# Loading and multiplying scan inputs by single units instead of pairs in a Mamba and mixture-of-experts layer

### What is the reference?

```python
x_dbl = xc @ W_xproj.T                       # RK + 2*NS columns, NS = 16
dt = softplus(x_dbl[..., :RK] @ W_dt.T + b_dt)     # DI = 128 channels
Bm, Cm = x_dbl[..., RK:RK + NS], x_dbl[..., RK + NS:]
A = -jnp.exp(A_log)
a = jnp.exp(dt[..., None] * A)               # per channel and state
bx = dt[..., None] * Bm[:, :, None, :] * xc[..., None]
def step(h, inp):
    a_t, b_t, c_t = inp
    h = a_t * h + b_t
    return h, jnp.einsum('bdn,bn->bd', h, c_t)
```

### Which lines change?

The ring `dd` goes from four slots of two units to eight slots of one unit, with the same bytes. Each load fetches one unit's dt and dt*x, so that a partition's contiguous row is 4 KB instead of 8 KB, and waits for the scan of the unit that held the slot. GpSimd multiplies 128x512 at a time, four units ahead, and each scan waits for its own product.

```diff
-SLOTS = 4
-AHEAD = 2
+SLOTS = 8
+AHEAD = 4
-        dd = sb("dd", [P, SLOTS, 2, 2, T])
+        dd = sb("dd", [P, SLOTS, 2, T])
...
-                def load(c, j):
+                def load(c, u):
-                    q, r, _ = group(2 * j)
-                    rows = spill[c % 2, r, :, q:q + 2].rearrange("d q w t -> d (q w t)")
-                    to = dd[:, j % SLOTS].rearrange("p q w t -> p (q w t)")
+                    q, r, _ = group(u)
+                    rows = spill[c % 2, r, :, q].rearrange("d w t -> d (w t)")
+                    to = dd[:, u % SLOTS].rearrange("p w t -> p (w t)")
                     for d0, d1 in ((0, ROWS_A), (ROWS_A, JU)):
-                        part = rows[d0:d1].unsqueeze(0).to_broadcast([NS, d1 - d0, 4 * T])
-                        sp.dma_start(to[NS * d0:NS * d1], part).then_inc(sem[f"load{j % SLOTS}"], 16)
+                        part = rows[d0:d1].unsqueeze(0).to_broadcast([NS, d1 - d0, 2 * T])
+                        sp.dma_start(to[NS * d0:NS * d1], part).then_inc(sem[f"load{u % SLOTS}"], 16)
...
-                        for j in range(SLOTS - 1):
-                            sp.wait_ge(*after("scan", i, (c, 2 * j + 1)))
-                            load(c, j + SLOTS)
...
-                        sp.wait_ge(*after("scan", i, (c, 2 * SLOTS - 1)))
-                        load(c, 2 * SLOTS - 1)
+                    for u in range(SLOTS):
+                        if u == 6:
...
+                                sp.wait_ge(*after("dtx", i, c))
+                                sp.dma_start(spill[cn % 2].rearrange("r d q w t -> q (r d) (w t)"), v2[:].rearrange("p w t -> p (w t)")).then_inc(sem[f"spilt{cn % 2}"], 16)
+                        if on(0, i):
+                            sp.wait_ge(*after("scan", i, (c, u)))
+                            load(c, u + SLOTS)
                     if on(prep(c), i):
                         sp.wait_ge(*after(f"spilt{cn % 2}", i, c))
...
-                        for j in range(SLOTS):
-                            sp.wait_ge(*after("scan", i, (c, 2 * (j + SLOTS) + 1)))
-                            load(cn, j)
+                        for u in range(SLOTS):
+                            sp.wait_ge(*after("scan", i, (c, u + SLOTS)))
+                            load(cn, u)
...
-                    act.wait_ge(*load_after(i, c, u // 2, 1))
+                    act.wait_ge(*load_after(i, c, u, 2))
...
                             dve.wait_ge(*exp_after(i, c, u))
+                            dve.wait_ge(*bx_after(i, c, u))
                             if u % 2 == 0:
-                                dve.wait_ge(*bx_after(i, c, u // 2))
...
-                    at = dd[:, j % SLOTS, :, 1, :]
-                    tt(at, at, bs[:, c % 2, :].unsqueeze(1).to_broadcast([P, 2, T]), ALU.mult).then_inc(sem["bx"], 1)
+                    at = dd[:, u % SLOTS, 1, :]
+                    tt(at, at, bs[:, c % 2, :], ALU.mult).then_inc(sem["bx"], 1)
...
-                        if u % 2 == 0:
-                            j = u // 2 + AHEAD
+                        if u + AHEAD < UNITS:
+                            if on(0, i):
+                                drive(c, u + AHEAD)
+                        elif on(0 if c + 1 < CH else -1, i):
+                            drive((c + 1) % CH, u + AHEAD - UNITS)
```

More of the change, by code:

```diff
@@ L80 @@
 PAIRS = UNITS // 2
-SLOTS = 4
-AHEAD = 2
+SLOTS = 8
+AHEAD = 4
 _two = [((c, j), 0) for c in range(CH) for j in range(PAIRS)]
-_ahead = [((c, j), 0) for c in range(CH) for j in range(PAIRS) if c or j >= AHEAD] + [((0, j), -1) for j in range(AHEAD)]
+_ahead = [((c, u), 0) for c in range(CH) for u in range(UNITS) if c or u >= AHEAD] + [((0, u), -1) for u in range(AHEAD)]
 _exp = [((c, u), 0) for c in range(CH) for u in range(UNITS) if c or u >= 2] + [((0, u), -1) for u in range(2)]
@@ L283, in exp_after, with bx_after, load_after @@
             return after("exp", i, (c, u), back=1 if c == 0 and u < 2 else 0)
[L285 to L291, removed]
+        def bx_after(i, c, u):
+            return after("bx", i, (c, u), back=1 if c == 0 and u < AHEAD else 0)
+        def load_after(i, c, u, early):
+            return after(f"load{u % SLOTS}", i, (c, u), back=1 if c == 0 and early <= u < SLOTS else 0)
         def rounds(eng, one):
@@ L332, in load @@
                     for d0, d1 in ((0, ROWS_A), (ROWS_A, JU)):
-                        part = rows[d0:d1].unsqueeze(0).to_broadcast([NS, d1 - d0, 4 * T])
-                        sp.dma_start(to[NS * d0:NS * d1], part).then_inc(sem[f"load{j % SLOTS}"], 16)
+                        part = rows[d0:d1].unsqueeze(0).to_broadcast([NS, d1 - d0, 2 * T])
+                        sp.dma_start(to[NS * d0:NS * d1], part).then_inc(sem[f"load{u % SLOTS}"], 16)
                 for c in range(CH):
                     cn = (c + 1) % CH
-                    if on(0, i):
-                        for j in range(SLOTS - 1):
-                            sp.wait_ge(*after("scan", i, (c, 2 * j + 1)))
-                            load(c, j + SLOTS)
@@ L342, in one @@
[L342 to L347, removed]
-                        sp.wait_ge(*after("scan", i, (c, 2 * SLOTS - 1)))
-                        load(c, 2 * SLOTS - 1)
+                    for u in range(SLOTS):
+                        if u == 6:
+                            if c == 2:
+                                store(1)
+                            if on(prep(c), i):
+                                sp.wait_ge(*after("dtx", i, c))
[3 more added lines that the diff above has]
+                            load(c, u + SLOTS)
@@ L597, in exp @@
                 def exp(c, u):
-                    act.wait_ge(*load_after(i, c, u // 2, 1))
-                    f(pa[:, u % 4, :], dd[:, u // 2 % SLOTS, u % 2, 0, :], ACT.Exp, scale=col("A", group(u)[2])).then_inc(sem["exp"], 1)
+                    act.wait_ge(*load_after(i, c, u, 2))
+                    f(pa[:, u % 4, :], dd[:, u % SLOTS, 0, :], ACT.Exp, scale=col("A", group(u)[2])).then_inc(sem["exp"], 1)
                 for c in range(CH):
@@ L822, in one @@
                             dve.wait_ge(*exp_after(i, c, u))
+                            dve.wait_ge(*bx_after(i, c, u))
                             if u % 2 == 0:
-                                dve.wait_ge(*bx_after(i, c, u // 2))
                                 tail = (c, u // 2) == (CH - 1, PAIRS - 1)
                                 dve.wait_ge(*after("saved", i, (c, u // 2), back=0 if tail else 1))
-                            nc.vector.tensor_tensor_scan(pa[:, u % 4, :], pa[:, u % 4, :], dd[:, u // 2 % SLOTS, u % 2, 1, :],
+                            nc.vector.tensor_tensor_scan(pa[:, u % 4, :], pa[:, u % 4, :], dd[:, u % SLOTS, 1, :],
                                                          state_at(i % PER_IMAGE, n), ALU.mult, ALU.add).then_inc(sem["scan"], 1)
@@ L982, in one, with drive @@
             def one(i):
[L983 to L988, removed]
-                    at = dd[:, j % SLOTS, :, 1, :]
-                    tt(at, at, bs[:, c % 2, :].unsqueeze(1).to_broadcast([P, 2, T]), ALU.mult).then_inc(sem["bx"], 1)
+                def drive(c, u):
+                    if u == 0:
+                        pool.wait_ge(*after("ga_evac", i, ((c - 1) % CH, "B")))
+                    pool.wait_ge(*load_after(i, c, u, AHEAD))
+                    at = dd[:, u % SLOTS, 1, :]
+                    tt(at, at, bs[:, c % 2, :], ALU.mult).then_inc(sem["bx"], 1)
                 for c in range(CH):
```

### Where does the old version spend its time?

How to read it: one execution, slowest core, us unless ns; L and a number is a source line. 1 busy time by engine, 2 the same in 40 slices (tenths; PEclk the granted TensorE clock), 3 DMA queues, 4 the chain that set the end, 5 groups by cost and what they waited for, 6 DMA issues and landing times. The chain is left out here.

```text
span 7149.2 us, 47321 instructions
## 1 busy us (share of the span) xinstructions
PE 4973.8 (70%) x12674; PEld 1626.5 (23%) x12674; DVE 5643.9 (79%) x6068; ACT 4138.4 (58%) x7116; POOL 3131.3 (44%) x1508
## 2 busy tenths in 40 slices
PE   3467667777677776677766777766777767777668
PEld 0122222222222222222222222222222222222223
DVE  5787787788887778877878878788788778778783
ACT  4556556565656565565555565655665555655554
POOL 2444444444544444444444444444444444444441
PEclk7678788887887887888878888878888878888789
DMA  5766666666766666666667666666666666666671
GB/s 159 186 172 172 165 175 173 169 168 161 186 169 167 169 173 169 179 170 176 166 162 180 170 168 172 170 167 175 174 177 166 167 175 175 168 177 167 160 187 34
DMA packets 201971, 1199.92 MB, mean 168 GB/s; under 512 B 36272, under 2 KB 37328, under 8 KB 70376
## 3 DMA queue, kind: packets, MB, share of 16 engines
q1 hardware_dynamic: 201704, 1196.90, 65.6%
HBM read 1112.87 MB, written 83.89 MB: 167 GB/s over the span
## 5 line engine op out<-in xcount | busy, mean ns | idle before, releaser
L990 POOL TENSOR_TENSOR dd<-dd,bs 128x1024 f32<-128x1024 f32 x1024 | 2480.9, 2423 | 2995.7 <-DMA dd<-spill 2994.9
L827 DVE TENSOR_TENSOR_SCAN pa<-pa,state,dd 128x512 f32<-128x512 f32 x2048 | 2578.5, 1278 | 657.6 <-ACT pa L600 573.7
L600 ACT ACTIVATE pa<-dd,small_s 128x512 f32<-128x512 f32 x2048 | 1375.9, 684 | 562.5 <-DMA dd<-spill 535.6
L796 DVE TENSOR_TENSOR hy<-pa,cs 128x1024 f32<-128x1024 f32 x1024 | 1246.5, 1217 | 19.1
L391 PE MATMUL ga<-tn_s,w_s 128*128 128x512 f32 x2048 | 1121.8, 689 | 37.9 <-ACT gl L586 22.4
L411 PE MATMUL gd<-hc,w_s 128*128 128x512 f32 x2048 | 1038.6, 640 | 35.9 <-DVE hc L833 35.9
L595 ACT ACTIVATE state<-pa 128x2 f32<-128x2 f32 x1024 | 172.6, 169 | 1157.6 <-DVE hy L796 1156.4
L383 PE MATMUL py<-hy,red_s 128*32 128x512 f32 x4096 | 681.8, 745 | 147.9 <-DVE hy L796 147.9
L391 PEld LDWEIGHTS ga<-tn_s,w_s 128*128 128x128 f32 x2048 | 408.1, 213 | 654.0 <-issue 478.6
L411 PEld LDWEIGHTS gd<-hc,w_s 128*128 128x128 f32 x2048 | 398.5, 203 | 654.7 <-issue 591.2
L391 PE MATMUL ga<-sq,mean_s 128*128 128x512 f32 x384 | 280.9, 855 | 355.9 <-ACT sq L714 244.5
(11 more groups left out here) (135 smaller groups left out, 6378.4 us busy)
## 6 DMA issues: line engine op xcount, KB each, us to landing
dd<-spill SPq DMA_DIRECT2D x1024, 768.0 KB, 6.5
dd<-spill SPq DMA_DIRECT2D x1024, 256.0 KB, 9.3
spill<-v SPq DMA_DIRECT2D x128, 512.0 KB
xn_s<-in_x SPq DMA_DIRECT2D x32, 512.0 KB, 13.7
x_s<-in_x SPq DMA_DIRECT2D x32, 512.0 KB, 12.5
out_y<-fin_s SPq DMA_DIRECT2D x64, 256.0 KB, 7.3
w_s<-in_w SPq DMA_DIRECT2D x2, 2048.0 KB
wf_s<-in_wf SPq DMA_DIRECT2D x1, 256.0 KB
```

Source lines behind the costliest of these rows:

```text
L600: f(pa[:, u % 4, :], dd[:, u // 2 % SLOTS, u % 2, 0, :], ACT.Exp, scale=col("A", group(u)[2])).then_inc(sem["exp"], 1)
L796: tt(hy[:, at:at + 2, :], pa[:, 2 * j % 4:2 * j % 4 + 2, :], cs[:, c % 2, :].unsqueeze(1).to_broadcast([P, 2, T]), ALU.mult).then_inc(sem[ ...
L827: nc.vector.tensor_tensor_scan(pa[:, u % 4, :], pa[:, u % 4, :], dd[:, u // 2 % SLOTS, u % 2, 1, :], state_at(i % PER_IMAGE, n), ALU.mult, ...
L990: tt(at, at, bs[:, c % 2, :].unsqueeze(1).to_broadcast([P, 2, T]), ALU.mult).then_inc(sem["bx"], 1)
```

### How fast was the old version?

| | value |
|---|---|
| time, median of 2 runs | 7165.43 us |
| profiled execution: its own time | 7151.07 us |
| profiled execution: span | 7149.2 us |
| VectorE (DVE) busy | 5643.9 us, 79% |
| TensorE (PE) busy | 4973.8 us, 70% |
| ScalarE (ACT) busy | 4138.4 us, 58% |
| GpSimd (POOL) busy | 3131.3 us, 44% |
| mean granted TensorE clock | 0.81 |
| DMA, hardware queue | 1196.90 MB, 65.6% of 16 engines |
| loads dd<-spill | 1024 of 768 KB and 1024 of 256 KB, 6.5 and 9.3 us to landing |
| one issue of a load on SyncE | 591 ns, median |

### What did the forecast say?

VectorE, busy for 79% of the span, was taken to set the pace. A third of 270 us less waiting, about 90 us, was the gain, with GpSimd's added work costing nothing; the forecast was 7090 us, range 6980 to 7200 us.

### Faster or slower?

Faster: a run takes 4.3% less time than it did.

The changed kernel takes 6854.28 us (median of 2 runs, 6851.48 to 6857.09) against 7165.43 us: a ratio of 0.9566, 95% interval 0.9494 to 0.9638, 311 us less. The profiled executions show 6849.6 us of span against 7149.2 us.

A forecast was written before the change was run, and what follows sets the result against it.

The forecast's parts named there:

- off the path: GpSimd's products: two of 1.27 us for one of 2.34 add 205 us on an engine 44% busy, costing no time.
- The loads' term: Loads of dt and dt*x at chunk turns: half-size loads land 2.1 us sooner, exponentials wait 270 us less, about 90 gained.
- The long waits that were to stay: Scans' wait for ScalarE's exponentials: one stall of 10 to 15 us in each of 32 tiles, 320 to 480 us stays.
- The feared loss: DMA loads at a chunk's turn: rate down a tenth, 1.6 us per 16 us, 7270 us; slower by over 2%: 0.06.

### Why the prediction missed

The forecast was a gain of 1% (7090 us, 6980 to 7200); the time fell by 4.3% to 6854.28 us. The direction was right, the size was not. The main cause of the gain is that GpSimd's instructions became half as long, so that VectorE stood still behind them for less time: with that alone the kernel took 6981.75 us instead of 7142.78.

**The main cause was not in the sum.** GpSimd's products had been put down as off the path, because GpSimd is busy 44% of the time and two products of 1.27 us in place of one of 2.34 us only make it work longer. That step failed. GpSimd did work longer, by 257.5 us where 205 us were forecast. But its operations are on the path, because VectorE, busy 79%, stands still behind them: an elementwise VectorE operation from SBUF to SBUF that starts while a GpSimd operation is under way is held until that one ends, and then runs at its usual speed. In the trace before, 410 such operations lost 496 us, every one with a GpSimd operation running at its start; in the trace after they lost 309 us. Operations with an operand in PSUM (the scans at 1278 ns, the products with C at 1217 ns) kept their length. Halving the products alone, with loads as before, took VectorE's busy time from 5643.9 to 5394.4 us and the kernel from 7142.78 us (the kernel before, measured beside it) to 6981.75 us, 161 us or 2.3%. With the scans of a pair made to wait for both products, so that only the length was changed, it was 6986.0 against 7140.34 us. So the length of GpSimd's instructions, not when their results are ready, is the larger part of the measured gain.

The Trainium skill states this in "SBUF — State Buffer", section "Who interferes with whom": a DVE (VectorE) instruction with two SBUF inputs contends with a GpSimd instruction that reads SBUF, and an instruction in a two-port mode contends with GpSimd too; whichever of them comes second blocks fully. The trace agrees: a multiplication of four columns ended at 3456.57 us, with the 2.35 us product that had held it up ending at 3456.56 us.

The sign stood in the trace before. Two multiplications of one shape on VectorE, 128x512 from SBUF to SBUF, had means of 729 and 1196 ns (`v<-ge,za` and `za<-ge,za`), with no idle time to explain the second. The sum looked at idle time alone, and this loss is booked as busy.

**The loads' term had the right mechanism and was too small.** It was 90 us, a third of 270 us of waits of the exponentials, on the ground that the evacuations behind them in ScalarE's queue move up. (Taken from 7165.43 us this gives 7075 us; the forecast said 7090 without a term for the other 15.) Unit loads with the old products took 7019.26 us, 124 us less, and ScalarE's waits for loads fell by 245.6 us (535.6 to 290.0). About half came through to the end, not a third. That it is ScalarE's earlier start, and nothing in the DMA itself, was shown by making each exponential wait for both loads of its pair: 7146.84 us, no gain left, and the wait back at 562.9 us. Where it came through differs. With unit loads alone, the scans' short waits for exponentials (all but one long stall in a tile) fell from 124 to 30 us, VectorE's waits for the second MLP product fell from 227.2 to 150.3 us and those for the late experts' hidden values from 155.3 to 91.2 us, the work further on that the forecast had in mind. In the changed kernel these two waits stand at 228.0 and 175.0 us, and it is the scans' short waits alone that fell, to 10 us. Why the gain sits in one place or the other was not tried. Nor was it tried whether TensorE's mean granted clock gave part of it: it was 0.826 with unit loads alone and in the changed kernel, 0.81 before, and 0.809 where each exponential waited for both loads.

**The two parts add up.** 0.9774 x 0.9832 = 0.9610, inside the measured interval of 0.9494 to 0.9638. Nothing further is needed, and a small gain from their meeting is not excluded. In the full change VectorE is busy 65 us more than with the products alone: 474 of its operations were held there and lost 309 us, against 345 and 231 us. One place that shows it: adding the gated output to x took 1207 ns before and 1944 ns after; none of its 32 started beside a GpSimd operation before, and 25 after.

**The long waits that were to stay, stayed.** The forecast kept 320 to 480 us of the scans' wait as work of ScalarE and TensorE, one stall in each of the 32 tiles. There are 31 of them, one in each of 31 tiles, always at the third scan of the fourth chunk: 450 us in all before and 459 us after. This part of the forecast, drawn from a single stretch of 8 us, was right.

**The feared loss did not come.** The way to the other side was that 4 KB rows and twice the completions cost a tenth of the DMA rate. The DMA's share fell from 65.6% to 64.3% of a shorter span, and two saturated stretches moved 247 GB/s before and 272 after. The Trainium skill, in "DMA: Bandwidth & Descriptors", section "Bandwidth", advises batches of 1 MiB or more. Its table was measured with DMAs issued from GpSimd; here all are issued from SyncE. No run here shows a penalty for loads of 384 and 128 KB in place of 768 and 256 KB: cutting the loads without any other use of it gave a ratio of 1.0015 (1.0 to 1.0029).

**A slot's own release is not resolved.** With both loads of a pair released by its second scan the changed kernel took 6870.0 us, ratio 0.9623 (0.9606 to 0.9641), which overlaps the change's own interval.

### What carries over to other kernels?

Where GpSimd works beside a busy VectorE, compare the shortest and the mean duration of each elementwise VectorE operation whose operands all lie in SBUF: here what was between them was time lost to GpSimd, and it is booked as busy, not as a wait. Then cut GpSimd's instructions, even if it works longer in all: here 8% more GpSimd work (3131.3 to 3384.5 us) bought 249.5 us of VectorE's busy time and 161 us of the kernel's, while a second halving bought only 26 and 36 us more, as more operations met a busier GpSimd. Cutting a load pays where its consumer can start on the first piece (7019.26 us here), and not where it waits for both pieces all the same (7146.84 us).

### What was not expected of the hardware?

Rows of 4 KB were no dearer by the byte than rows of 8 KB in these repeated loads: the packets took 239 ns on average after and 517 ns before, so twice 239 is 478 ns for the same bytes; the packets of 4 bytes that go with them, nearly twice as many after, took 14 to 16 ns each.

A held VectorE operation gets on 0.11 to 0.18 us before the GpSimd operation's recorded end: so it was for all 410 in the trace before.

The blocking shows in both directions: the time that GpSimd's operations took beyond the shortest of their kind rose from 118 us to 227 us as their number rose from 1508 to 2532. Of the GpSimd operations, 210 took over 150 ns too long before and 385 after, and beside the start of every one an elementwise VectorE operation from SBUF to SBUF was running or just starting. So short instructions also wait more often themselves.
